# A state space block and a mixture of experts in one kernel: a start on the first rows alone, and packed expert numbers loaded in batches

## The chip, the cores and the metric

The kernel runs on one core of a Trainium2 chip. A core has TensorE (PE, matrix products), VectorE (DVE), ScalarE (ACT), GpSimd (POOL) and SyncE (SP, which issues most transfers), and they run side by side and meet at semaphores. The metric is the device time of one launch in microseconds, as a median of runs.

## What is computed

8192 rows of 128 numbers (32 sequences of 256) pass through two residual blocks.

```python
x = x + layernorm(mamba(layernorm(x)))      # D_INNER 256, D_STATE 16, convolution of 4
x = x + layernorm(moe(layernorm(x)))        # 32 experts of 128 hidden, top 4, and a shared one of 512

# mamba: x_inner, z = split(x @ W_in.T); x_conv = silu(causal_conv(x_inner))
# delta, B, C = split(x_conv @ W_x.T); delta = softplus(delta @ W_dt.T + b_dt)
# state = exp(delta * A) * state + B * x_conv ; y = sum(state * C) + x_conv * D
# out = (y * silu(z)) @ W_out.T
# moe: scores = softmax(x @ router_w.T + bias); the 4 best, renormalized
# out = sum over the 4 of score * down_e(silu(gate_e x) * up_e x) + shared expert
```

## The kernel before

Rows are worked on in 16 units of 512 rows (two sequences, four tiles of 128 rows). All is FP32 but for the B and C numbers and the selection matrix, which are split in bf16 parts. Every engine has its program written out by hand, in order, and all waits are on semaphores; there is no scheduler. The kernel has two blocks; each begins when the one before has ended on all engines.

**Setup and scan block** (lines 297 to 1224). SP issues the rows of unit 0 (s_x0), 19 weight loads (NWD, semaphore s_w, the identity idf among them), the selection matrix `sel` (1.5 MB, s_sel), the rows of units 1 to 15 in one transfer (s_xr), and from_on. TensorE waits for all of s_w and first multiplies W_x by W_dt (into wdelta, copied by ScalarE, L838). VectorE takes the moments of unit 0 (x_moments, L1166 and L1170), builds wcomb, the convolution folded into W_in (L1181), and then takes the moments of all other tiles and their mean (x_mean) before its first body. ScalarE computes the reciprocal deviations (L830, L832) in the same two steps, with body(-2) between them and all others behind the second. GpSimd makes selb, the bf16 selection (L944).

Then every engine runs body(u). A body holds the 16 chunks of unit u and the preparation of u+1 and u+2: x_norm(u+2), transposed and copied (L695, L422, L667); projections of u+1, eight passes each for two halves (L441), z (L451), B and C (L462), delta (L474); high_parts (L737, L740), first_rest on VectorE (L979), softplus. A chunk is: TensorE broadcasts B (L491), VectorE multiplies (L989) and scans (L995), ScalarE gives decays (L779), GpSimd multiplies by C (L889), TensorE sums the states (L510). Later units' normalization and routing follow inside the same bodies. Parts of 6, 6 and 4 units are routed at bodies 8, 14 and 18; from then on GpSimd scatters each unit's rows to the experts' slots with 16 indirect transfers (L135), reading them from `stage`, which is loaded from xn2_scratch by load_stage. Units 0 to 8 are scattered in this block (SCATTERED_IN_SCAN = 9).

**Expert block** (lines 1238 to the end). GpSimd scatters units 9 to 15, then gathers the experts' results of all 16 units (gather(v), 16 indirect transfers each, L1390, into one of two `rows` buffers; gather(v) waits until unit v-2 has been added). TensorE works on 88 groups of four expert tiles (ALL_GROUPS): transposes of the rows (tokens_T, L1440), gate and up (L1451), transposes of the hidden (L1465), down (L1474). Which expert a tile belongs to is a number; the four numbers of a group are packed in one integer in te_scratch. `experts(g)` loads it into a register of TensorE's sequencer (L1401), called for the next group in the middle of gate_up. Then 16 units of the shared expert, each of 4 chunks (L1417, L1419) and a down product of 32 passes (L1429). ScalarE does the silu and the copies, VectorE the products (L1622, L1633), evictions, and the additions of gathered rows (add_pick, L1663 and L1665, four steps a unit). Where an addition stands in VectorE's order is written out: units 0 to 7 from group add_group(v) = 42 + 5.7 v, units 8 to 15 from shared chunk add_chunk(v) = 1 + 7.5 (v - 8). A unit is finished by moments (L1677, L1681), the reciprocal deviation (finish_rstd, L1546 and L1548), a mean, normalizations (L1555), the residual addition (L1694) and a store. Deviations are taken in four batches of FB = 4 units.

SP's order at the start of this block is xT for two units, the stages of units 9 and 10, then the rows of the first four groups (NX = 4).

## Time and profile before

| | |
|---|---|
| median of 3 runs | 1678.6 us (1677.27 to 1679.13) |
| the profiled execution, its time | 1681.8 us |
| its span | 1679.7 us |
| mean granted TensorE clock | 0.941 |
| TensorE busy | 1454.5 us, 87% |
| VectorE busy | 1318.1 us, 78% |
| GpSimd busy | 1168.9 us, 70% |
| ScalarE busy | 867.0 us, 52% |

Times in rows are in microseconds from the start of the span. A row of the order of time has the start, the length, the engine, the line, the operation, what it writes and reads, how many instructions are merged, and in brackets how long the engine sat idle before and what released it. "issue" is idle time that no semaphore explains. SPq is SyncE issuing a transfer, PEld a weight load of TensorE. A matrix product in FP32 shows as two passes.

### The profile page before, as it was taken

The numbers are of one execution on the slowest core, as the hardware profiler recorded it, in microseconds if no ns is written. First come the engines' busy times: TensorE is split into PE (matmuls) and PEld (weight loads), VectorE is DVE, ScalarE is ACT, GpSimd is POOL, SyncE is SP. The second block draws the span as 40 slices with busy tenths as digits, with TensorE's granted clock in tenths as the row PEclk, the third lists the DMA queues.
The fourth block names the chain that finished last, engine by engine and source line by source line (L and its number), as shares of the span: only waits on it lengthen the run. The fifth ranks groups of instructions, "written<-read, shape, count | busy, mean of one in ns | idle before, by whom it ended". The sixth has DMA issues, their size and how long they took to land. (4 is left out here: it accounts for less than half of the span.)

```text
span 1679.7 us, 20019 instructions
## 1 busy us (share of the span) xinstructions
PE 1454.5 (87%) x5560; PEld 807.4 (48%) x5560; DVE 1318.1 (78%) x1925; ACT 867.0 (52%) x1574; POOL 1168.9 (70%) x764
## 2 busy tenths in 40 slices
PE   3589899989989979899899887745999999999996
PEld 1234344344444334444444423323788888876664
DVE  3599999999999999999999999952433455556665
ACT  1675586477567545675675644312344444433445
POOL 0276766676667647999999977975777776677760
PEclk8699999999999979999999978967999999999998
DMA  6133333324324313242232222265676667652331
GB/s 179 51 126 126 103 113 108 133 90 129 112 91 133 108 69 128 99 161 89 94 111 86 97 76 71 90 253 154 195 203 193 185 187 186 188 140 76 100 99 57
DMA packets 171802, 209.36 MB, mean 125 GB/s; under 512 B 17492, under 2 KB 136532, under 8 KB 163156
## 3 DMA queue, kind: packets, MB, share of 16 engines
q1 hardware_dynamic: 149556, 162.45, 31.2%
q0 software_dynamic: 16384, 33.59, 6.8%
q10 hardware_dynamic: 5760, 12.06, 2.1%
q8 instruction: 53, 0.87, 0.2%
q14 instruction: 49, 0.40, 0.1%
HBM read 130.96 MB, written 77.07 MB: 124 GB/s over the span
## 5 line engine op out<-in xcount | busy, mean ns | idle before, releaser
L889 POOL TENSOR_TENSOR ARENA<-ARENA 128x2048 f32<-128x2048 f32 x128 | 580.3, 4534 | 205.9 <-DVE ARENA L995 204.6
L995 DVE TENSOR_TENSOR_SCAN ARENA<-ARENA,RB 128x1024 f32<-128x1024 f32 x256 | 585.4, 2287 | 9.5 <-DVE RB L989 0.7
L510 PE MATMUL Y<-ARENA,idf 128*128 128x512 f32 x1024 | 509.7, 622 | 14.0 <-POOL ARENA L889 13.9
L779 ACT ACTIVATE ARENA<-dl,Aneg 128x510 f32<-128x510 f32 x512 | 337.3, 710 | 228.6 <-DVE ARENA L995 227.6
L989 DVE TENSOR_TENSOR RB<-xc,RB 128x1024 f32<-128x1024 f32 x256 | 309.4, 1208 | 7.2 <-PE RB L491 7.2
L1390 POOL DMA_INDIRECT rows<-ys_scratch,IDX x256 | 245.0, 957 | 93.9 <-issue 77.4
L135 POOL DMA_INDIRECT xs_scratch<-stage,IDX x256 | 250.3, 978 | 85.6 <-issue 69.7
L510 PEld LDWEIGHTS Y<-ARENA,idf 128*128 128x128 f32 x1024 | 198.8, 197 | 196.6 <-issue 152.0
L491 PE MATMUL RB<-bcs,selb 96*128 96x512 bf16 x512 | 159.3, 394 | 99.2 <-DVE ARENA L995 96.7
L1451 PE MATMUL PGU<-ARENA,xgT 128*128 x704 | 190.9, 395 | 10.7 <-issue 4.9
L1622 DVE TENSOR_TENSOR hg<-sg,PGU 128x512 f32<-128x512 f32 x88 | 60.5, 688 | 159.2 <-ACT sg L1519 158.2
L491 PEld LDWEIGHTS RB<-bcs,selb 96*128 96x128 bf16 x512 | 40.6, 100 | 277.4 <-DVE ARENA L995 197.8
L1519 ACT ACTIVATE sg<-PGU 128x512 f32<-128x512 f32 x88 | 52.6, 598 | 201.3 <-PE PGU L1451 201.3
L1451 PEld LDWEIGHTS PGU<-ARENA,xgT 128*128 128x128 f32 x704 | 120.4, 191 | 55.7 <-issue 45.7
L1474 PE MATMUL PY<-ARENA,hgT 128*128 x704 | 93.2, 275 | 0.0
L1633 DVE TENSOR_TENSOR hsb<-sg,PGU 128x512 f32<-128x512 f32 x64 | 43.5, 681 | 59.3 <-PE PGU L1419 48.8
L1513 ACT ACTIVATE sg<-PGU 128x512 f32<-128x512 f32 x64 | 38.0, 594 | 96.0 <-PE PGU L1417 93.8
L1641 DVE COPY yo<-PY 128x512 f32<-128x512 f32 x88 | 60.8, 691 | 32.2 <-PE PY L1474 32.2
L1474 PEld LDWEIGHTS PY<-ARENA,hgT 128*128 128x128 f32 x704 | 85.8, 192 | 0.6 <-issue 0.5
L1440 PE MATMUL PXT<-idf,xg 128*128 128x128 f32 x352 | 53.7, 276 | 22.7 <-DMA xg<-xs_scratch 22.7
L879 POOL TENSOR_TENSOR dl<-drel,dtmp 128x512 f32<-128x512 f32 x32 | 40.7, 1271 | 39.9 <-ACT dtmp L766 39.9
L1417 PE MATMUL PGU<-xT,ARENA 128*128 128x512 f32 x128 | 65.5, 593 | 0.3 <-DVE hsb L1633 0.3
(165 smaller groups left out, 1799.3 us busy)
## 6 DMA issues: line engine op xcount, KB each, us to landing
ARENA<-c_scratch SPq DMA_DIRECT2D x64, 1024.0 KB, 4.8
xs_scratch<-zrow SPq DMA_DIRECT2D x88, 256.0 KB, 6.8
xg<-xs_scratch SPq DMA_DIRECT2D x88, 256.0 KB, 3.5
ys_scratch<-yo SPq DMA_DIRECT2D x88, 256.0 KB
xn_scratch<-xn SPq DMA_DIRECT2D x16, 256.0 KB, 2.4
xn2T_scratch<-xn2T SPq DMA_DIRECT2D x16, 256.0 KB, 2.0
xs_scratch<-stage,IDX POOLq DMA_INDIRECT x256, 2.3
ARENA<-in_gate_upT ACTq DMA_DIRECT2D x1, 4096.0 KB, 15.6
```

Of the source, the lines that this page charges most:

```text
L135: pool.indirect_dma_start(xs_dram[PART_OF[v]], bass.IndirectOffsetOnAxis(ap=IDX[:, at:at + 1], axis=0), stage[v % 2][:, n // TOPK, :], Non ...
L491: t = pe.matmul(RB[k % 2][:, i * UT:(i + 1) * UT], selb[:, k // NH * NP2 + i, :], bcs[:, u % 2, :], start=True, stop=True)
L510: t = pe.matmul(Y[h][:], idf[:], state[k % H_RING][:, i * UT:(i + 1) * UT], start=False, stop=p == NPAIR - 1 and i == NP2 - 1)
L779: t = act.activation(a[:, i, :, 1:SEQ], dl[:, u % 2, h, :, 1:SEQ], ACT.Exp, scale=Aneg[:, h, n:n + 1])
L889: pool.tensor_tensor(state_pair[p % (H_RING // NH)], state_pair[p % (H_RING // NH)], Cq[n % CQ_RING][:, at_c:at_c + CW].unsqueeze(1).to_br ...
L989: dve.tensor_tensor(both, xc[:, u % 2, h, :].unsqueeze(1).to_broadcast([P, NP2, UT]), both, ALU.mult).then_inc(s_bx, 1)
L995: dve.tensor_tensor_scan(state[k % H_RING], decay[k % A_RING], RB[k % 2][:], 0.0, ALU.mult, ALU.add).then_inc(s_scan, 1)
L1390: pool.indirect_dma_start(rows[v % 2][:, n // TOPK, n % TOPK, :], None, ys_dram[q], bass.IndirectOffsetOnAxis(ap=IDX[:, at:at + 1], axis=0 ...
L1417: pe.matmul(PGU[step % 2][:, 0:UT], sgw[:, mm * P:(mm + 1) * P], xT[n % 2][:], start=True, stop=True).then_inc(s_gu, 1)
L1451: t = pe.matmul(PGU[step % 2][:, j * 2 * P:(j + 1) * 2 * P], xgT[g % 2][:, j * P:(j + 1) * P], WGU.rearrange("p e c -> p (e c)")[:, bass.d ...
L1474: t = pe.matmul(PY[o % 2][:, j * DM:(j + 1) * DM], hgT[g % 2][:, j * P:(j + 1) * P], WD.rearrange("p e c -> p (e c)")[:, bass.ds(column(es ...
L1641: dve.tensor_copy(yo[g % 2][:].rearrange("p j d -> p (j d)"), PY[o % 2][:]).then_inc(s_ev, 1)
```

## The change

It has these parts.

- Start: idf has its own semaphore s_id and is loaded first, s_w has 18 loads. The rows are loaded as unit 0, unit 1, units 2 to 8 (28 tiles, s_xa) and units 9 to 15 (28 tiles, s_xb). TensorE waits for s_id alone before body(-2); the product of W_x and W_dt (combine_delta) moves into body(-1), behind the projections. VectorE takes the mean of unit 0 at once, the moments and mean of unit 1 after the weights, the moments of the 28 tiles of s_xa before body(-1) and those of s_xb after it; the mean of all 56 tiles stands in body(0). ScalarE follows with x_rstd.
- Selection: the matrix `sel` is no longer loaded. Three 32x32 corners of the identity are, and GpSimd's copy into selb repeats each number 128 times.
- Block boundary: the stage of unit 9 is loaded at the end of the scan block. In the expert block SP issues the groups' rows first, then the stage of unit 10, then xT.
- Packed numbers: experts(first, end) loads a slice of numbers with one call. Two slices of 22 are loaded before the first transposes, one before group 22 and one before group 44.
- Additions: add_group(v) = 45 + 5.7 v.
- Finishing batches: units 0 to 4, 5 to 9, 10 to 14 and 15 in order of finishing, and the table of Exp and Ln is loaded by hand before the wait for the moments.

```diff
-            self32 = setup[0:3 * 2 * NS, 0:2 * NS * P]
+            eye3 = setup[0:3 * 2 * NS, 0:2 * NS]
...
-            NWD = 19
+            NWD = 18
+            XA, XB = 9 * TPU, TILES
...
                 sp.dma_start(X2[:, 0:TPU, :], unit_rows(x, 0)).then_inc(s_x0, 16)
+                sp.dma_start(idf[:], ident).then_inc(s_id, 16)
...
-                sp.dma_start(self32, sel).then_inc(s_sel, 16)
-                sp.dma_start(X2[:, TPU:TILES, :],
-                             x[UT:TOK, :].rearrange("(j p) d -> p j d", p=P)).then_inc(s_xr, 16)
+                sp.dma_start(X2[:, TPU:2 * TPU, :], unit_rows(x, 1)).then_inc(s_x1, 16)
+                for r in range(3):
+                    sp.dma_start(eye3[r * 2 * NS:(r + 1) * 2 * NS, :], ident[0:2 * NS, 0:2 * NS]).then_inc(s_sel, 16)
+                sp.dma_start(X2[:, 2 * TPU:XA, :], x[2 * UT:XA * P, :].rearrange("(j p) d -> p j d", p=P)).then_inc(s_xa, 16)
+                sp.dma_start(X2[:, XA:XB, :], x[XA * P:XB * P, :].rearrange("(j p) d -> p j d", p=P)).then_inc(s_xb, 16)
...
                 sp.wait_ge(s_stx, 16 * UNITS)
+                load_stage(sp, SCATTERED_IN_SCAN)
...
                     project_x(u + 1, 1, 1)
+                    if u == -1:
+                        combine_delta()
...
-                for n in range(-2, UNITS):
+                pe.wait_ge(s_id, 16)
+                body(-2)
+                pe.wait_ge(s_w, 16 * NWD)
+                for n in range(-1, UNITS):
                     body(n)
...
+                act.wait_ge(s_set, 2 + A_RING)
+                x_rstd(0, 0, TPU)
+                body(-2)
+                act.wait_ge(s_w, 16 * NWD)
+                act.activation(Apos[:], Apos[:], ACT.Exp).then_inc(s_ap, 1)
+                x_rstd(1, TPU, 2 * TPU)
                 act.wait_ge(s_an, 1)
-                for n in range(-1, UNITS):
+                body(-1)
+                x_rstd(2, 2 * TPU, XA)
+                x_rstd(3, XA, XB)
+                for n in range(UNITS):
                     body(n)
...
-                pool.tensor_copy(selb[:], self32.rearrange("p (s m) -> p s m", s=2 * NS)).then_inc(s_sel, 1)
+                pool.tensor_copy(selb[:], eye3.unsqueeze(2).to_broadcast([3 * 2 * NS, 2 * NS, P])).then_inc(s_sel, 1)
...
                     x2_moments(u - 2)
+                    if u == 0:
+                        x_mean(2 * TPU, XB, 4)
...
-                dve.wait_ge(s_xr, 16)
-                x_moments(TPU, TILES, 2)
-                x_mean(TPU, TILES, 2)
+                dve.wait_ge(s_x1, 16)
+                x_moments(TPU, 2 * TPU, 2)
+                x_mean(TPU, 2 * TPU, 2)
...
+                set_keepgoing(PARTS[0][1] * TPU)
+                dve.wait_ge(s_xa, 16)
+                x_moments(2 * TPU, XA, 3)
+                body(-1)
+                dve.wait_ge(s_xb, 16)
+                x_moments(XA, XB, 4)
...
-                return 42 + 57 * v // 10
+                return 45 + 57 * v // 10
...
-            FB = 4
-            BATCHES = UNITS // FB
+            BATCH_AT = (0, 5, 10, 15, UNITS)
+            BATCHES = len(BATCH_AT) - 1
...
+                for g in range(NX):
+                    load(g)
+                load_stage(sp, SCATTERED_IN_SCAN + 1)
                 for n in range(2):
                     load_turned(n)
-                for v in (SCATTERED_IN_SCAN, SCATTERED_IN_SCAN + 1):
-                    load_stage(sp, v)
-                for g in range(NX):
-                    load(g)
...
-                def experts(g):
+                def experts(first, end):
...
-                    return nc.values_load_multi_w_load_instructions(
-                        te_dram[g:g + 1].unsqueeze(0), engines=[mybir.EngineType.PE], min_val=0,
-                        max_val=most, skip_runtime_bounds_check_because="its four numbers are minima with NE - 1")[1][0]
+                    return zip(range(first, end), nc.values_load_multi_w_load_instructions(
+                        te_dram[first:end].unsqueeze(0), engines=[mybir.EngineType.PE], min_val=0,
+                        max_val=most, skip_runtime_bounds_check_because="its four numbers are minima with NE - 1")[1])
...
-                        if j == 1 and g + 1 < ALL_GROUPS:
-                            after = experts(g + 1)
...
+                QG = ALL_GROUPS // 4
+                es = dict(experts(0, QG))
+                es.update(experts(QG, 2 * QG))
                 tokens_T(0)
                 pe.wait_ge(s_ew, 32)
-                es = {0: experts(0)}
                 for g in range(ALL_GROUPS):
-                    es[g + 1] = gate_up(g, es[g])
+                    if g in (QG, 2 * QG):
+                        es.update(experts(g + QG, g + 2 * QG))
+                    gate_up(g, es[g])
...
                 def finish_rstd(b):
-                    mine = slice(b * FB * TPU, (b + 1) * FB * TPU)
-                    act.wait_ge(s_fmv, (b + 1) * FB)
+                    mine = slice(BATCH_AT[b] * TPU, BATCH_AT[b + 1] * TPU)
+                    act.preload_act_table_set(EXP_LN)
+                    act.wait_ge(s_fmv, BATCH_AT[b + 1])
```

## Rows read from the trace of the kernel before

**Rows 1.** Windows: stretch, length, busy of PE, PEld, DVE, ACT, POOL, clock, DMA
```profile
110.00:1080.00 970.00, 860.89 (x2447) 381.35 (x2447) 942.37 (x973) 586.37 (x1047) 736.76 (x339) 0.95 0.31 105
1150.00:1490.00 340.00, 327.07 (x2058) 272.95 (x2059) 153.66 (x305) 137.07 (x259) 246.42 (x259) 0.99 0.68 187
1500.00:1660.00 160.00, 159.66 (x731) 100.37 (x730) 104.08 (x333) 66.95 (x124) 98.42 (x102) 1.00 0.32 89
```

**Rows 2.** Order of time, from the start to the first scan
```profile
7.83 0.20 ACT L832 ACTIVATE xrs<-xln 128x4 f32<-128x4 f32 x1
...
12.32 1.43 DVE L1181 TENSOR_TENSOR wcomb<-ARENA 128x256 f32<-128x256 f32 x4 [4.92 <-DMA wbc<-in_W_xT]
...
16.45 1.64 ACT L695 ACTIVATE xn<-X,xnm,xrs 128x128 f32<-128x128 f32 x4
...
19.94 6.20 PE L441 MATMUL PA<-xnT,wcomb 128*128 128x512 f32 x8 [0.69 <-ACT xnT L667]
...
25.98 3.60 PE L441 MATMUL PB<-xnT,wcomb 128*128 128x512 f32 x8
...
33.90 11.31 DVE L1166 BATCH_NORM_STATS2 xst<-X 128x6 f32<-128x128 f32 x58 [19.60 <-DMA X<-in_x]
...
45.64 4.05 DVE L1170 BATCH_NORM_AGGREGATE xmv<-xst 128x2 f32<-128x6 f32 x60
...
60.70 0.69 DVE L979 TENSOR_TENSOR r<-PA,bcs 96x512 f32<-96x512 f32 x1 [9.02 <-ACT csb L740]
...
68.57 1.23 DVE L989 TENSOR_TENSOR RB<-xc,RB 128x1024 f32<-128x1024 f32 x1 [7.18 <-PE RB L491]
...
69.84 2.29 DVE L995 TENSOR_TENSOR_SCAN ARENA<-ARENA,RB 128x1024 f32<-128x1024 f32 x1
```

**Rows 3.** Transfers issued up to 70 us: size, us to landing (last: other rows)
```profile
ARENA<-in_sel SPq DMA_DIRECT2D x1, 1536.0 KB, 10.0
...
X<-in_x SPq DMA_DIRECT2D x1, 0.5 KB, 22.5
```

**Rows 4.** Order of time of SP, start of the expert block
```profile
1144.92 0.81 SPq L1355 DMA_DIRECT2D xT<-xn2T_scratch  x2
...
1147.18 2.52 SPq L1345 DMA_DIRECT2D xg<-xs_scratch  x4
```

**Rows 5.** Order of time of PE: first transposes, groups 86 and 87
```profile
1151.82 1.09 PE L1440 MATMUL PXT<-idf,xg 128*128 128x128 f32 x4 [22.71 <-DMA xg<-xs_scratch]
...
1487.69 2.28 PE L1451 MATMUL PGU<-ARENA,xgT 128*128 x8
...
1491.57 1.89 PE L1451 MATMUL PGU<-ARENA,xgT 128*128 x8
```

**Rows 6.** The instructions of line 1401: ns, shortest, median, longest
```profile
L1401 PEldq TENSOR_LOAD <-te_scratch x88: 470/490/954, 1151.8 to 1487.9; - x88
```

**Rows 7.** POOL: waits, two groups of the page, last gather, scatter's landing
```profile
POOL xs_scratch L135 <- DMA stage<-xn_scratch: 14.7, 3, 10.7
...
POOL rows L1390 <- DVE SH L1665: 16.2, 9, 3.7
...
L1390 POOL DMA_INDIRECT rows<-ys_scratch,IDX x256 | 245.0, 957 | 93.9 <-issue 77.4
L135 POOL DMA_INDIRECT xs_scratch<-stage,IDX x256 | 250.3, 978 | 85.6 <-issue 69.7
...
1632.62 0.95 POOL L1390 DMA_INDIRECT rows<-ys_scratch,IDX  x1 [0.30 <-issue]
...
xs_scratch<-stage,IDX POOLq DMA_INDIRECT x256, 2.3
```

**Rows 8.** Order of time: unit 15's first addition; chunk 56 on PE
```profile
1637.10 0.87 DVE L1663 TENSOR_SCALAR SH<-rows,WT 128x128 f32<-128x128 f32 x4
...
1640.05 1.02 PE L1417 MATMUL PGU<-xT,ARENA 128*128 128x512 f32 x2
```

**Rows 9.** Order of time of ACT, after the last moments
```profile
1668.27 1.28 ACT L1548 ACT_TABLE_LOAD   x1
...
1670.02 6.26 ACT L1555 ACTIVATE SH<-SH,fnm,frs 128x128 f32<-128x128 f32 x16 [0.24 <-DVE fnm L1687]
```

More of the change, by code:

```diff
@@ L404, in _, with combine_delta @@
             def _(pe):
-                pe.wait_ge(s_w, 16 * NWD)
-                for kc in range(NH):
-                    for mm in range(NH):
-                        last = pe.matmul(RB[kc][:, 0:DI], wxd[:, mm, kc * P:(kc + 1) * P], wdt[:, mm, :],
-                                         start=mm == 0, stop=mm == NH - 1)
-                    last.then_inc(s_wdm, 1)
+                def combine_delta():
+                    for kc in range(NH):
+                        for mm in range(NH):
+                            last = pe.matmul(RB[kc][:, 0:DI], wxd[:, mm, kc * P:(kc + 1) * P], wdt[:, mm, :],
+                                             start=mm == 0, stop=mm == NH - 1)
+                        last.then_inc(s_wdm, 1)
                 def transposed(f):
@@ L690, in x_norm @@
                         return
-                    act.wait_ge(s_xnm, 1 if f == 0 else 2)
+                    act.wait_ge(s_xnm, min(f, 2) + 1)
                     if f > 0:
@@ L790, in copy_xn2T, with x_rstd, combined_delta @@
                     act.activation(xn2T[:], PA[:], ACT.Copy).then_inc(s_xn2T, 1)
+                def x_rstd(i, first, end):
+                    act.wait_ge(s_xmv, i + 1)
+                    act.activation(xln[:, first:end], xmv[:, first:end, 1], ACT.Ln, bias=eps[:]).then_inc(s_xln, 1)
+                    act.wait_ge(s_xln, i + 1)
+                    act.activation(xrs[:, first:end], xln[:, first:end], ACT.Exp, scale=-0.5).then_inc(s_xrs, 1)
+                def combined_delta():
+                    for kc in range(NH):
+                        act.wait_ge(s_wdm, kc + 1)
+                        act.activation(wdelta[:, kc, :], RB[kc][:, 0:DI], ACT.Copy).then_inc(s_wdc, 1)
                 def body(u):
@@ L827, in _ @@
                 act.wait_ge(s_eps, 1)
-                for i, tiles in enumerate((slice(0, TPU), slice(TPU, TILES))):
-                    act.wait_ge(s_xmv, i + 1)
-                    act.activation(xln[:, tiles], xmv[:, tiles, 1], ACT.Ln, bias=eps[:]).then_inc(s_xln, 1)
-                    act.wait_ge(s_xln, i + 1)
-                    act.activation(xrs[:, tiles], xln[:, tiles], ACT.Exp, scale=-0.5).then_inc(s_xrs, 1)
-                    if i == 0:
-                        act.wait_ge(s_w, 16 * NWD)
-                        act.activation(Apos[:], Apos[:], ACT.Exp).then_inc(s_ap, 1)
-                        for kc in range(NH):
-                            act.wait_ge(s_wdm, kc + 1)
-                            act.activation(wdelta[:, kc, :], RB[kc][:, 0:DI], ACT.Copy).then_inc(s_wdc, 1)
-                        act.wait_ge(s_set, 2 + A_RING)
-                        body(-2)
+                act.wait_ge(s_set, 2 + A_RING)
[4 more added lines that the diff above has]
+                x_rstd(1, TPU, 2 * TPU)
                 act.wait_ge(s_an, 1)
-                for n in range(-1, UNITS):
+                body(-1)
+                x_rstd(2, 2 * TPU, XA)
+                x_rstd(3, XA, XB)
+                for n in range(UNITS):
                     body(n)
@@ L1196, in _ @@
                     dve.memset(field[:, j:j + 1], float(1 << FIELD + FIELD_BITS * j))
+                set_keepgoing(PARTS[0][1] * TPU)
[4 more added lines that the diff above has]
+                x_moments(XA, XB, 4)
                 dve.wait_ge(s_fo, 16)
                 dve.tensor_copy(from_on16[:], from_on_sb[:]).then_inc(s_rc, 1)
-                set_keepgoing(PARTS[0][1] * TPU)
-                for n in range(-2, UNITS):
+                for n in range(UNITS):
                     body(n)
+                evict_logits(UNITS - 3)
+                pick(UNITS - 3)
                 last, last_part, n = UNITS - 1, NPART - 1, PARTS[-1][1]
-                evict_logits(last - 2)
-                pick(last - 2)
                 last_residual(last - 1)
@@ L1316, in mamba_moe_kernel, with batch_of @@
             FINISHED = sorted(range(UNITS), key=finished_chunk)
-            FB = 4
-            BATCHES = UNITS // FB
+            BATCH_AT = (0, 5, 10, 15, UNITS)
+            BATCHES = len(BATCH_AT) - 1
+            def batch_of(i):
+                return max(b for b in range(BATCHES) if BATCH_AT[b] <= i)
             def moments_chunk(i):
@@ L1445, in gate_up @@
                     step = step_of_group(g)
-                    after = None
                     pe.wait_ge(s_xtc, g + 1)
```

21 lines of the change are left out of this document (11 added, 10 removed).

## The prediction

> **What bounds the kernel now.** I read the windows by stage first, then the waits of the whole span, then the order of time where a wait is long, and last the chain. In the long scan stage VectorE is busy 942 of 970 us [rows 1]; nothing that the diff touches is in there but one small VectorE instruction. So the scan stage moves as a block and the question is what lies before and behind it. Before it: VectorE waits 19.6 us for the rows of all other units, computes their moments for 15.8 us more (33.90 to 49.7), and only then does ScalarE go on with unit 0, whose own rows came long ago [rows 2, 3]. Behind it: TensorE is busy 327 of 340 us in the expert groups and all of the shared stage [rows 1], and GpSimd issues row scatters and then row gathers all the while, about 1.26 us each [rows 7]. The chain that ended last is TensorE's matmuls from 1147 us on, then a tail of ScalarE's normalizations. The reader is to see two things: the start is a wait for data nobody needs yet, and after the scan two engines are within some 30 us of each other.
>
> **The start.** Before: the first scan starts at 69.84. The path after: the 18 loads of s_w land at 12.32 as now (idf is moved ahead of them, the same bytes), wcomb takes 1.43, so TensorE can begin the projections at 13.75 instead of 19.94 [rows 2]. xn and its transposes no longer stand behind wcomb: ScalarE has the first unit's factor at 8.03, the mean follows, and from the first xn to the end of the copy it is 3.5 us now (16.45 to 19.94), so it is done by 12, hidden. The eight and eight projection passes take 9.6 us now (the first eight 6.20, the second 3.60, ending at 29.6) [rows 2]: done at 23.4. The moved combine_delta is 8 passes of half the columns, so half of 3.60, to 25.2. Then z, B/C and the first delta, 4 passes or 1.7 us each, on TensorE to 30.3; on ScalarE silu z, a table load of 1.28 [rows 9] and x_norm, 1.64, bring high_parts to 30.4, and its two copies first_rest to 31.6 against 60.70 now. From first_rest to the first scan it is 9.1 us, the same instructions after: 40.7. One thing is in the way on VectorE: after first_rest come the moments of 28 tiles, 28 x (0.195 + 0.068) = 7.4 us by the rows of 58 tiles in 11.31 and 60 aggregates in 4.05 [rows 2], and a cast, so the multiply, now at 68.57, comes at 39.8 rather than 39.5, and the scan 1.3 later. First scan at 41.1: a gain of 28.7 us. Bounds: 24 if every pass is as slow as the first eight, and 31 if all are like the second eight.
>
> What hides what: the first 28 tiles of rows (1.8 MB) must land before their moments. 5.5 MB of rows and selection landed between 12 and 33.9, 250 GB/s [rows 3]; without the 1.5 MB of selection the second unit lands at about 14, the first part at 21 and the last at 28. Their moments end at 29, before first_rest at 31.6. If that cover is gone each us late is a us. The selection: three tiny loads replace one of 10.0 us [rows 3], so GpSimd's copy from it starts some 6 us sooner than now; nobody needs it before 38, and it ended before 30 even now. Four small activations for the two later row batches and one VectorE mean stand ahead of or in body 0: 1 us of ScalarE that has 586 of 970 us busy [rows 1], nothing. On SP the loads of rows are issued ahead of the C columns as now, and SP is through with them before 32.
>
> **The block after the scan.** It starts at 1144.92 by SP's first issue [rows 4]. SP's order becomes the group's rows first (now issued at 1147.18, there for TensorE at 1151.82), then stage, then xT, so TensorE starts its first transposes at about 1148.6: 3.2 us earlier [rows 4, 5]. The stage of unit 9 is loaded ahead of the block's end, after a wait for the scatter of unit 7, behind which only end-of-block waits are queued. So GpSimd's first scatter is at 1145.3 instead of 1150.05, after a wait of 10.7, and with earlier loads its other two waits for a stage, 4.0 together, go [rows 7].
>
> **The packed numbers.** 88 times TensorE's sequencer does a load of one number, median 0.490 us, up to 0.954 [rows 6]. What it costs shows in the last group, the only one without: its eight gate/up passes take 1.89, those of the group before it 2.28 [rows 5]. Summed over groups 1 to 86, from the first pass of each to the next work on TensorE against the last group's, it is 30.6 us, 0.36 each. That goes. It comes back as four batches of 22: two before the first transposes, when TensorE waits for rows anyway, and two exposed inside the loop. No row shows a load of more than one number. Bounds: 0.49 a batch (one instruction, nothing for more numbers), and 22 x 0.954 = 21 us (22 of the slowest). I take 0.8 a batch, near the row of one, as the call is given the whole slice: hidden before the start (3.7 us of cover), and 0.6 each exposed after, 1.2 in all. TensorE's path through groups and shared work then gains 3.2 + 30.6 - 1.2 = 32.6 us.
> The Trainium skill, page "Runtime: NRT & Kernel Launch", section "Instruction fetch mechanics", says that a TENSOR_LOAD costs about 200 ns for each register, even in bulk; a batch would be 4.4 us by this. The row of one number, 0.49, is over that figure, and no row shows a bulk one.
>
> **Who sets the end then.** GpSimd. Its instructions stay the same: a gather takes (245.0 + 77.4) / 256 = 1.26 us with the idle time ahead of it that nothing explains, a scatter (250.3 + 69.7) / 256 = 1.25, and 1.26 after the scan. From 1145.3, 112 scatters x 1.26 = 141.1, to 1286.4; 256 gathers x 1.26 = 322.6, to 1609.0; landed 2.3 us later by the indirect scatter's median, 1611.3 [rows 7]. Its waits for VectorE's additions, 16.2 us now, fall to a us or so, as the additions of a unit are then done before its buffer is needed again. Now the last gather is issued at 1632.62 and the first addition of unit 15 is at 1637.10 [rows 7, 8]. TensorE alone would put that addition at 1637.1 - 32.6 = 1604.5. So VectorE waits for gathers from unit 8 on (unit 8's addition is due at 1467.6 by TensorE, its rows land at 1470.5), with TensorE behind it. After unit 15's wait VectorE adds (1.1) and writes h (0.69), and TensorE, two chunks ahead by then, goes on with the chunk that now starts at 1640.05 [rows 8]: 1611.3 + 1.9 = 1613.2, a gain of 26.9. The shift of the additions by three groups (add_group 42 to 45) keeps them behind the gathers while groups take 3.5 us. Each due time here is TensorE's of now, less 3.2 and 0.36 for each group gone by, and three groups later: due 1316.5 for unit 0 (landed 1309), 1394.1 for unit 4 (landed 1390.3), 1452.4 for unit 7 (landed 1450.5). Covers of 2 to 7 us; if they are gone the time is GpSimd's again, not more.
>
> **The last batch.** Now 16 normalizations, 6.26 us, follow the last moments, with a table load of 1.28 between Ln and Exp [rows 9]. After: the last batch has one unit, but units 10 to 14 are normalized from 1664.1 on (in the times of now), so two of their five units come before the last moments (1668.6), then Ln, Exp, and 16 normalizations again, of units 12 to 15, end at 1675.4 against 1676.3. The gain is the table load less the last moments' later place: 0.8 us. Bounds 0 and 6.
>
> **Sum.** 28.7 + 26.9 + 0.8 = 56.4. The profiled execution has a span of 1679.7 and a time of 1681.8, 3.2 above the median of 1678.6: span 1623.3, time 1625.4, median 1622.2.
>
> **Rivals.**
> (a) TensorE sets the end after all: gathers keep ahead because scatters start sooner or cost less than these rows. Against: over 256 instructions the mean is within 0.01 us of the single ones. 28.7 + 32.6 + 0.8 = 62.1: 1616.5.
> (b) Numbers cost by the number, at half of what the single load's row shows, 0.245 [rows 6]: the first passes start at 1144.9 + 10.8 = 1155.7 (3.9 late), 30.6 gained, 2 x 5.2 lost: 16.3, less than GpSimd's 26.9, so TensorE sets the end. Total 45.8: 1632.8.
> At the skill's 0.2 us a register it would be 1628.9.
> (c) A batch is 22 loads one after another at the row's 0.49: 44 before the first group hold TensorE to 1166.5 (14.7 late), and 2 x 10.6 exposed: 5.3 us lost against 30.6 gained, total gain 24.2: 1654.4. For it: every load of the trace has one number.
> (d) Slower: the same, at the row's longest, 0.954. It decides from 88p - 6.9 - 30.6 - 29.5 = 3.4, that is p = 0.80 us a number. At 0.954 it is 17 us slower: 1695.6.
> (e) The start gains less: rows land late or the passes stay slow, or VectorE's moments of 28 tiles land between first_rest and the first multiply with more than 8 us. 5 us less: 1627.
> (f) The wait at the start isn't removed (something else needs all rows). The diff has no other consumer of them before body 0: 1651. Hardly.
>
> **How the numbers follow.** Forecast 0.55; (a) 0.14; (b) 0.11; (e) 0.10; (c) 0.07; (d) 0.02; (f) 0.01. The range takes the forecast with its bounds, (a), (b) and (e): 1614 to 1633. Within 0.2%, about what a measurement of this kernel can tell from none, is 3.4 us. Only (d) ends slower: 0.02; the same 0.01; faster 0.97.
>
> **What would show it.** The first scan near 41 us; the second batch of moments ended before first_rest; TENSOR_LOAD four times (88 says (c)) and its duration; gate/up passes of 1.73 in every group but 22 and 44; GpSimd's first scatter within 1 us of the block's start and no stage waits; VectorE idle before the first additions of units 8 to 15, released by gathers, with the last gather issued some 464 us after the first scatter; TensorE's idle in the shared stage 5 to 8 us. If VectorE never waits for a gather, (a) is right and my GpSimd sum is wrong. The scan stage must keep its length; if not, something that I call untouched was touched.

## The result and the profile after

| | before | after |
|---|---|---|
| median | 1678.2 us (1677.27 to 1679.13) | 1657.1 us (1655.52 to 1658.38, 4 runs) |
| profiled execution: time, span | 1681.8, 1679.7 | 1656.3, 1654.1 |
| mean granted TensorE clock | 0.941 | 0.951 |

The ratio is 0.9874 (95% interval 0.9857 to 0.9891): 21.2 us faster, where 56.4 were forecast. The time lies above the range of 1614 to 1633.

The order of time of the start, VectorE. It answers to [rows 2].

```profile
21.94 5.51 DVE L1186 BATCH_NORM_STATS2 xst<-X 128x6 f32<-128x128 f32 x28 [3.53 <-DMA X<-in_x]
...
30.84 0.69 DVE L997 TENSOR_TENSOR r<-PA,bcs 96x512 f32<-96x512 f32 x1 [1.39 <-ACT csb L749]
31.45 5.50 DVE L1186 BATCH_NORM_STATS2 xst<-X 128x6 f32<-128x128 f32 x28
36.98 1.96 DVE L1190 BATCH_NORM_AGGREGATE xmv<-xst 128x2 f32<-128x6 f32 x28
...
38.96 1.22 DVE L1007 TENSOR_TENSOR RB<-xc,RB 128x1024 f32<-128x1024 f32 x1
40.22 2.29 DVE L1013 TENSOR_TENSOR_SCAN ARENA<-ARENA,RB 128x1024 f32<-128x1024 f32 x1
```

The first scan starts at 40.22 instead of 69.84, 29.6 us earlier. The stage behind it kept its length, as the windows show; their columns are those of [rows 1]. VectorE is busy 942.31 of 970 us, as before, and the expert block starts at 1115.08, 29.8 us earlier.

```profile
80.00:1050.00 970.00, 849.84 (x2447) 376.69 (x2446) 942.31 (x973) 586.69 (x1047) 736.31 (x339) 0.97 0.31 105
1120.00:1460.00 340.00, 312.64 (x2091) 286.83 (x2092) 154.26 (x304) 139.54 (x264) 235.27 (x248) 0.95 0.66 185
```

So all that is missing was lost in the expert block. It took 1679.7 - 1144.9 = 534.8 us before and takes 1654.1 - 1115.1 = 539.0 now. The forecast had it 26.9 + 0.8 us shorter; it is 4.2 longer. The second window shows the first sign: TensorE is idle 27 us in it, against 13 before [rows 1].

The instructions of the line that loads the numbers (shortest, median, longest in ns, first and last start). Below them stand the first load alone, the first two together (so the second took 10057 ns), and the third and the fourth alone. It answers to [rows 6].

```profile
L1430 PEldq TENSOR_LOAD <-te_scratch x4: 3652/7820/10795, 1115.1 to 1294.1; - x4
...
L1430 PEldq TENSOR_LOAD <-te_scratch x1: 5582/5582/5582, 1115.1 to 1115.1; - x1
L1430 PEldq TENSOR_LOAD <-te_scratch x2: 5582/7820/10057, 1115.1 to 1120.7; - x2
L1430 PEldq TENSOR_LOAD <-te_scratch x1: 3652/3652/3652, 1212.5 to 1212.5; - x1
L1430 PEldq TENSOR_LOAD <-te_scratch x1: 10795/10795/10795, 1294.1 to 1294.1; - x1
```

The batches take 5.6, 10.1, 3.7 and 10.8 us, 30.1 together, where I had 0.8 each. The order of time of TensorE shows what stands behind them:

```profile
1130.84 1.09 PE L1469 MATMUL PXT<-idf,xg 128*128 128x128 f32 x4 [31.57 <-issue]
1133.00 3.77 PE L1479 MATMUL PGU<-ARENA,xgT 128*128 x8 [1.07 <-ACT xgT L1558]
...
1210.14 1.89 PE L1479 MATMUL PGU<-ARENA,xgT 128*128 x8
1216.64 3.38 PE L1479 MATMUL PGU<-ARENA,xgT 128*128 x8 [2.83 <-issue]
1221.62 1.89 PE L1479 MATMUL PGU<-ARENA,xgT 128*128 x8
```

The first transposes start 15.8 us after the block's start; before, it was 6.9 [rows 4, 5]. Undisturbed groups come every 3.5 us (1221.62, 1225.11, 1228.61). From group 21 to group 22 it is 6.5 us, and from 22 to 23 it is 5.0: the passes after the idle time are slower. The granted clock (the column before the last two) shows why:

```profile
1198.70:1212.00 13.30, 13.30 (x93) 12.28 (x91) 5.52 (x8) 5.69 (x11) 10.03 (x11) 1.00 0.75 218
1216.60:1220.20 3.60, 3.56 (x12) 2.93 (x13) 0.00 (x0) 0.15 (x1) 2.69 (x4) 0.60 0.44 140
1221.60:1235.60 14.00, 14.00 (x98) 12.97 (x97) 5.52 (x8) 6.32 (x13) 7.08 (x9) 1.00 0.68 189
```

The clock was full (2.4 GHz) while TensorE was at work, 0.60 on average, so mostly the lower level of 1.2 GHz, in the 3.6 us after the batch, and full again behind. In the same way the fourth batch, ahead of group 44, gives a period of 13.8 and one of 5.0. The two batches cost the loop (6.5 - 3.5) + (5.0 - 3.5) = 4.5 and 10.3 + 1.5 = 11.8 us, 16.3 in all where 1.2 were forecast.

GpSimd's waits in the expert block and its order of time. They answer to [rows 7].

```profile
POOL rows L1419 <- DVE SH L1695: 17.6, 1, 17.6
...
POOL xs_scratch L135 <- DMA stage<-xn_scratch: 11.4, 4, 4.8
```

```profile
1115.65 2.85 POOL L135 DMA_INDIRECT xs_scratch<-stage,IDX  x1 [6.19 <-POOLq L148]
...
1267.95 0.95 POOL L135 DMA_INDIRECT xs_scratch<-stage,IDX  x1 [0.30 <-issue]
1269.21 0.97 POOL L1419 DMA_INDIRECT rows<-ys_scratch,IDX  x1 [0.31 <-issue]
...
1307.96 0.94 POOL L1419 DMA_INDIRECT rows<-ys_scratch,IDX  x1 [0.30 <-issue]
1326.52 0.94 POOL L1419 DMA_INDIRECT rows<-ys_scratch,IDX  x1 [17.61 <-DVE SH L1695]
...
1610.93 0.95 POOL L1419 DMA_INDIRECT rows<-ys_scratch,IDX  x1 [0.30 <-issue]
```

The first scatter is where it was forecast, 0.6 us into the block. But the stage waits didn't go, so the first gather is at block + 154.1 (forecast 141.5), and gather(2), the first to reuse a buffer, waits 17.6 us until unit 0 has been added. The order of time of VectorE shows when that was:

```profile
1314.63 0.87 DVE L1693 TENSOR_SCALAR SH<-rows,WT 128x128 f32<-128x128 f32 x4
...
1325.12 1.13 DVE L1695 SCALAR_TENSOR_TENSOR SH<-rows,WT,SH 128x128 f32<-128x128 f32 x4
...
1613.36 0.88 DVE L1693 TENSOR_SCALAR SH<-rows,WT 128x128 f32<-128x128 f32 x4 [5.85 <-DMA rows<-ys_scratch,IDX]
```

The four steps of unit 0 stand in groups 45 to 48, and group 45 comes late. The last row is unit 15's first addition (it answers to [rows 8]): VectorE waited 5.85 us for the last gather's rows. GpSimd does set the end, as forecast, but 33 us later than forecast: last gather at block + 495.8 against 462.8 (1609.0, less one gather of 1.26, less 1144.9). Behind it the tail is as reckoned: 43.2 us from the last gather to the end of the span; forecast were 44.3, which is 1679.7 - 26.9 - 0.8 less 1607.7. The order of time of ScalarE in the tail, which answers to [rows 9]:

```profile
1642.63 1.28 ACT L1574 ACT_TABLE_LOAD   x1
1643.93 0.30 ACT L1576 ACTIVATE fln<-fmv,eps 128x4 f32<-128x4 f32 x1
...
1644.37 6.25 ACT L1585 ACTIVATE SH<-SH,fnm,frs 128x128 f32<-128x128 f32 x16
```

Still 16 normalizations after the last moments, in spite of the short batch. The table load now lies beside the last moments instead of between Ln and Exp.

### The profile page after: what moved, and what is told of

Its sections match the earlier page's. It is cut to its first block and busy times, and to the rows that moved or that the text cites. A ratio compares the mean times of both kernels' runs of the same rounds, so it can differ in the third digit from the quotient of the medians.

```text
span 1654.1 us, 19941 instructions
## 1 busy us (share of the span) xinstructions
PE 1422.4 (86%) x5560; PEld 811.1 (49%) x5560; DVE 1320.2 (80%) x1926; ACT 861.8 (52%) x1573; POOL 1169.3 (71%) x764
## 5 line engine op out<-in xcount | busy, mean ns | idle before, releaser
L514 PE MATMUL Y<-ARENA,idf 128*128 128x512 f32 x1024 | 495.1, 607 | 15.3 <-POOL ARENA L907 15.2
L514 PEld LDWEIGHTS Y<-ARENA,idf 128*128 128x128 f32 x1024 | 195.1, 194 | 193.6 <-issue 146.9
L1479 PE MATMUL PGU<-ARENA,xgT 128*128 x704 | 171.7, 388 | 15.6 <-issue 13.0
L1479 PEld LDWEIGHTS PGU<-ARENA,xgT 128*128 128x128 f32 x704 | 129.9, 195 | 32.0 <-issue 17.0
L445 PE MATMUL PA<-xnT,wcomb 128*128 128x512 f32 x128 | 64.7, 631 | 2.1 <-DVE wcomb L1202 2.1
```

What stands on the lines that cost most here:

```text
L445: t = pe.matmul(PX[h][:].rearrange("p (b t) -> p b t", b=UB), wcomb[:, k, h * P:(h + 1) * P], xnT[:, :, k:k + SEQ], start=k == 0, stop=k = ...
L514: t = pe.matmul(Y[h][:], idf[:], state[k % H_RING][:, i * UT:(i + 1) * UT], start=False, stop=p == NPAIR - 1 and i == NP2 - 1)
L1479: t = pe.matmul(PGU[step % 2][:, j * 2 * P:(j + 1) * 2 * P], xgT[g % 2][:, j * P:(j + 1) * P], WGU.rearrange("p e c -> p (e c)")[:, bass.d ...
```

## The experiments

Medians of 4 runs (10 for the second), each beside the kernel before on the same chip, there 1681.3, 1681.2 and 1681.6 us for the three groups of kernels. The intervals of the ratios are 2 to 6 us either way.

| kernel | us | against before, us | ratio (95%) |
|---|---|---|---|
| changed kernel | 1657.1 | -21.2 | 0.9874 (0.9857 to 0.9891) |
| start_alone | 1653.3 | -28.0 | 0.9839 (0.9807 to 0.9872) |
| loads_alone | 1678.6 | -2.7 | 0.9984 (0.9974 to 0.9994) |
| single_again | 1654.8 | -26.5 | 0.9851 (0.9829 to 0.9872) |
| quads | 1636.6 | -44.7 | 0.9730 (0.9714 to 0.9746) |
| aligned24 | 1640.6 | -40.6 | 0.9758 (0.9737 to 0.9780) |
| quads_row | 1632.5 | -48.8 | 0.9703 (0.9687 to 0.9719) |
| added42 | 1647.1 | -34.2 | 0.9789 (0.9772 to 0.9805) |
| single_added42 | 1648.0 | -33.6 | 0.9799 (0.9779 to 0.9819) |
| row_added44 | 1632.5 | -49.1 | 0.9707 (0.9688 to 0.9726) |
| row_old_batches | 1637.7 | -43.9 | 0.9722 (0.9691 to 0.9752) |
| row_old_boundary | 1636.9 | -44.7 | 0.9734 (0.9714 to 0.9754) |

**The start alone.** The kernel before with the new start and selection and nothing else.

```diff
-                return 45 + 57 * v // 10
+                return 42 + 57 * v // 10
...
-                    if g in (QG, 2 * QG):
-                        es.update(experts(g + QG, g + 2 * QG))
-                    gate_up(g, es[g])
+                    es[g + 1] = gate_up(g, es[g])
```

(against the changed kernel; the block's order and the finishing batches are those of before too)

> The kernel before with the start of the change alone: rows in four loads, selection from the identity, the combined product moved. Packed numbers one by one, the old order at the block boundary, the old additions and finishing batches. Theory (the start keeps its gain, the rest of the change loses some of it): the first scan at 40.2 as in the changed kernel, the expert block as long as before (534.8 us from SP's first issue in it), so 1678.2 - 29.6 = 1648.6, 1647 to 1651. Rival (part of the start's gain is lost further on, in the scan stage or at its end): over 1654.

Measured: 28.0 us faster, first scan at 40.80, block start at 1116.57. By this the start keeps what it gained in the trace (29.6 us), within an interval of 5.5 us. It alone is 6.8 us more than the whole change brought, so the rest of the change costs.

**The loads alone.** The kernel before with the numbers in batches of 22.

```diff
-                es = {0: experts(0)}
+                es = dict(experts(0, QG))
+                es.update(experts(QG, 2 * QG))
...
-                    es[g + 1] = gate_up(g, es[g])
+                    if g in (QG, 2 * QG):
+                        es.update(experts(g + QG, g + 2 * QG))
+                    gate_up(g, es[g])
```

> The kernel before with the packed numbers in four batches of 22 alone. Theory (a batch holds TensorE's sequencer 3.7 to 10.8 us as the changed kernel's trace shows): 30.6 us gained, 8.9 lost at the first transposes and 16.3 in the loop, TensorE sets the end: about 1673, 1669 to 1679. Rival (the batches cost little, and the changed kernel loses its expert block's gain to the order of transfers and the shifted additions): 1645 to 1655.

Measured: 2.7 us faster; the four loads again span the same lengths:

```profile
L1401 PEldq TENSOR_LOAD <-te_scratch x4: 3672/7891/10337, 1145.6 to 1324.8; - x4
```

Four batches of 22 cost the kernel nearly what 88 single loads cost.

**What a load costs.** The kernel before, and behind its work loads of 1 to 32 numbers at several first numbers, twice over, first from te_scratch in DRAM and then from a copy of it in a row of SBUF. A product that uses the register stands behind each load. The outputs are those of before. It ran once.

```diff
+                SIZES = (1, 2, 4, 8, 16, 32)
+                for source in (te_dram.unsqueeze(0), te_row[:]):
+                    for again in range(2):
+                        for n in SIZES:
+                            measured(source, 0, n)
+                        for first in range(0, ALL_GROUPS, ALL_GROUPS // 4):
+                            measured(source, first, ALL_GROUPS // 4)
+                        for first in (1, 2, 6, 14):
+                            measured(source, first, 4)
```

> The kernel before with 56 more loads of packed numbers at TensorE's end, when all outputs are stored and the chip is quiet: 1, 2, 4, 8, 16 and 32 numbers from the first on, 22 from numbers 0, 22, 44 and 66, and 4 from numbers 1, 2, 6 and 14, each twice, first from DRAM and then from a row in SBUF. Each is followed by a small product that uses one number; the outputs are unchanged, and the span grows by these loads. Theory (a number has a price of its own): 22 numbers from DRAM 3.5 to 11 us, 32 more than 5, rising with the count. Rival (one round trip for all, stretched by traffic): 22 numbers under 1.5 us here. Between the two batches of the changed kernel of 3.7 and 5.6 us and those of 10.1 and 10.8, a difference by the first number's place is expected to return here if it is alignment, and to vanish if it is traffic.

Four of the loads from DRAM, each alone in its window: 4 numbers from number 0, 4 from number 1, 22 from 0, 22 from 22.

```profile
L1484 PEldq TENSOR_LOAD <-te_scratch x1: 527/527/527, 1680.4 to 1680.4; - x1
...
L1484 PEldq TENSOR_LOAD <-te_scratch x1: 1758/1758/1758, 1715.5 to 1715.5; - x1
...
L1484 PEldq TENSOR_LOAD <-te_scratch x1: 3155/3155/3155, 1688.9 to 1688.9; - x1
...
L1484 PEldq TENSOR_LOAD <-te_scratch x1: 9410/9410/9410, 1692.4 to 1692.4; - x1
```

| numbers, from | DRAM, ns (two repeats) | SBUF row, ns |
|---|---|---|
| 1, from 0 | 492, 497 | 491, 310 |
| 2, from 0 | 1160, 918 | 551, 548 |
| 4, from 0 | 527, 527 | 345, 345 |
| 8, from 0 | 972, 978 | 599, 603 |
| 32, from 0 | 3748, 3624 | 2131, 2127 |
| 22, from 0 and 44 | 3155 to 3349 | 1850 to 1852 |
| 22, from 22 and 66 | 9407 to 9607 | 5208 to 5214 |
| 4, from 1, 2, 6, 14 | 1748 to 2022 | 995 to 1011 |

Four numbers that begin at a multiple of four cost nearly what one does (0.53 against 0.49). If the first number is no multiple of four (1, 2, 6, 14, 22 and 66 were tried), each number costs nearly as one: 22 take 9.4 us, 0.43 each. From 0, 22 are five fours and two single ones: 7 steps of 0.45 are 3.2. That sorts the changed kernel's batches: they begin at 0, 22, 44 and 66, the second and the fourth at no multiple of four. The first took 5.6 at the block's start and 3.2 here. At that start GpSimd's scatters and SP's loads run too, but nothing here tells which of them lengthened it.

**The changed kernel with single loads again.**

```diff
-                    if g in (QG, 2 * QG):
-                        es.update(experts(g + QG, g + 2 * QG))
-                    gate_up(g, es[g])
+                    es[g + 1] = gate_up(g, es[g])
```

> The changed kernel with the packed numbers loaded one by one inside gate_up, as before; all else as changed. Theory: the 8.9 and 16.3 us go, the 30.6 come back, the first transposes start some 6 us after the block's start instead of 15.8, gather 2 waits less than 17.6 us; TensorE sets the end some 3 to 4 us earlier than in the kernel before, so 1678.2 - 29.6 - 4 = 1644.5, 1641 to 1648. Rival (transfers and shifted additions are the cause): 1655 or more.

Measured: 26.5 us faster than before, not 36.8. The expectation fell, and this is the run that showed a second cause. TensorE starts its groups early here (first gate/up at block + 5.7) and yet the end is no earlier than with the start alone. The trace shows GpSimd's gather(2) again in wait for unit 0's additions, 11.8 us, and VectorE, for unit 15, in wait for the last gather:

```profile
1314.78 0.94 POOL L1419 DMA_INDIRECT rows<-ys_scratch,IDX  x1 [11.80 <-DVE SH L1695]
```

```profile
1611.85 0.87 DVE L1693 TENSOR_SCALAR SH<-rows,WT 128x128 f32<-128x128 f32 x4 [5.97 <-DMA rows<-ys_scratch,IDX]
```

At 3.88 us a group, three groups are 11.6 us: by this add_group 45 instead of 42 is that wait, and the next runs test it. Four later gathers wait some 3.2 us each, so all waits for additions are 24.5 us here.

**The place of the additions.** The changed kernel with the old place, with its batches of 22 and with single loads:

```diff
-                return 45 + 57 * v // 10
+                return 42 + 57 * v // 10
```

> The changed kernel with the additions of units 0 to 7 three groups earlier, at 42 + 5.7 v as in the kernel before; batches of 22 as changed. Theory (gather 2 waits 17.6 us for the additions of unit 0, and all gathers behind it are late): gather 2 waits about 7, the gathers end some 10 us earlier, TensorE then sets the end: 8 to 10 us under the changed kernel. Rival (gathers are not what ends the block): within 2 us of it.

> The changed kernel with its numbers loaded one by one as before, and with the additions placed from group 42 as before, instead of 45. If the place of unit 0's additions is what sets the end through the third gather (my theory), the additions come three groups or 11.6 us earlier than in the kernel with single numbers and 45; the third gather can then be issued at 1303.7, two units of 20.2 us behind the first at 1263.3, against 1314.8, and GpSimd would end 11 us earlier. TensorE with single numbers is then late next: it starts its groups 5.7 us behind the block's start, against about 9.7 in the kernel with only the start changed, which ended 28.0 us under its before. So 4 us more, 32 us under the kernel before: 1649, with last gather near 1600. If the place of the additions doesn't matter, it stays at 26.5 under: 1655.

Measured: 34.2 and 33.6 us faster than before, so the one number 42 is worth 13 us (batches) and 7 us (single loads) beside 45. The second is what was expected (32), the first gained 13 where 8 to 10 were expected. In the first gather(2) waits 7.7 us instead of 17.6, in the second 1.4. In the second all waits for additions are 16.9 us instead of 24.5, 7.6 less, which is the gain:

```profile
1303.14 0.94 POOL L1419 DMA_INDIRECT rows<-ys_scratch,IDX  x1 [1.44 <-DVE SH L1695]
```

The place written for groups of 3.5 us holds GpSimd up when groups come late. With 42, batches and single loads end within 1 us of each other.

**Loads of an aligned four.** One load of four numbers in every fourth group, from DRAM:

```diff
+                        if j == 1 and (g + 1) % 4 == 0 and g + 1 < ALL_GROUPS:
+                            more = experts(g + 1, g + 5)
+                    return more
...
-                es = dict(experts(0, QG))
-                es.update(experts(QG, 2 * QG))
+                es = dict(experts(0, 4))
```

> The changed kernel with the packed numbers loaded four at a time from a multiple of four, inside gate_up of every fourth group, from DRAM: 22 loads. Theory (an aligned four costs what one does, 0.53 us; a number out of line 0.43 each; TensorE's lateness then holds the additions, and these hold gather 2): gate/up passes longer only in every fourth group, gather 2 waits under 4 us instead of 17.6, the expert block some 22 us shorter than the changed kernel's, so 1.3% under it and about 43 us under the kernel before. Rival (the block's length is set by GpSimd and the transfers, whatever the loads): within 8 us of the changed kernel.

Four batches that all begin at a multiple of four (0, 24, 48, 72):

```diff
+                FROM = (0, 24, 48, 72, ALL_GROUPS)
+                es = dict(experts(FROM[0], FROM[1]))
+                es.update(experts(FROM[1], FROM[2]))
...
-                    if g in (QG, 2 * QG):
-                        es.update(experts(g + QG, g + 2 * QG))
+                    if g in FROM[1:3]:
+                        es.update(experts(*FROM[FROM.index(g) + 1:FROM.index(g) + 3]))
```

> The changed kernel with batches that begin at multiples of four: 0 to 23, 24 to 47, 48 to 71 and 72 to 87 instead of four of 22. Theory (what made two of the four batches 10 us long is their first number's place, 22 and 66): each batch about 3.5 us, none over 5.7; the first transposes at some 8 us into the block instead of 15.8; the expert block about 16 us shorter than the changed kernel's. Rival (traffic stretches them, the place does not matter): batches of 3 to 11 us as before, time as the changed kernel within 3 us.

The same fours from a row of SBUF, which one small transfer fills at the block's start:

```diff
-                        te_dram[first:end].unsqueeze(0), engines=[mybir.EngineType.PE], min_val=0,
+                        te_row[0:1, first:end], engines=[mybir.EngineType.PE], min_val=0,
...
+                sp.dma_start(te_row[:], te_dram.unsqueeze(0)).then_inc(s_row, 16)
```

> As the kernel with four numbers at a time, but from a row in SBUF into which SP copies them at the start of the expert block. Theory (an aligned four from SBUF takes 0.345 us on the quiet chip against 0.527 from DRAM): gate/up passes of every fourth group longer by 0.1 to 0.25 us instead of 0.36, 3 to 5 us less on TensorE's path; the end moves only if TensorE sets it, so 0 to 5 us under the DRAM version. Rival (the copy delays the first rows and nothing comes back): 0 to 2 us over it.

Measured: 44.7, 40.6 and 48.8 us faster than before. The expectations of the times held; that of a wait missed narrowly, as gather(2) waits 4.3 us in quads where under 4 were expected. The loads of aligned24, then of quads_row:

```profile
L1430 PEldq TENSOR_LOAD <-te_scratch x4: 2196/4024/4745, 1116.1 to 1300.7; - x4
```

```profile
L1433 PEldq TENSOR_LOAD <-te_row x22: 328/332/522, 1117.2 to 1420.6; - x22
```

Moving the batches' borders from 22 to 24 (which leaves 16 numbers for the last batch) is worth 19 us against the changed kernel, with nothing else touched. With the fours the stage waits are gone, and what is left of the wait of gather(2), of quads_row's waits of GpSimd:

```profile
POOL xs_scratch L135 <- POOLq L148: 6.2, 1, 6.2
POOL rows L1422 <- DVE SH L1699: 2.8, 1, 2.8
```

The end still follows the gathers: unit 15's first addition waits 5.07 us for them.

**Three edits of the best version.** One group earlier for the additions; the old finishing batches with the automatic table load; SP's old order at the block's start.

```diff
-                return 45 + 57 * v // 10
+                return 44 + 57 * v // 10
```

> The kernel with aligned fours from an SBUF row, additions one group earlier (44 for 45). There the third gather still waited 2.8 us for unit 0's additions. One group is 3.5 us: the wait goes, the last gather moves from 1588.3 to about 1585.5, the time gains 2 to 3 us: 51 under the kernel before, if the end still follows the gathers. If VectorE now stands in wait for the rows of unit 1 to 7 in front of TensorE's evictions, nothing is gained or up to 3 us lost.

```diff
-            BATCH_AT = (0, 5, 10, 15, UNITS)
+            BATCH_AT = (0, 4, 8, 12, UNITS)
...
-                    act.preload_act_table_set(EXP_LN)
```

> The kernel with aligned fours from an SBUF row, with the four finishing batches of four units and the automatic table load as before. By my reckoning the last batch of one unit and the table loaded are worth 0.8 us: 48 under the kernel before instead of 48.8. If the short last batch is worth what its size suggests, it would be 5 to 6 us slower: 43 under.

```diff
-                load_stage(sp, SCATTERED_IN_SCAN)
...
-                for g in range(NX):
-                    load(g)
-                load_stage(sp, SCATTERED_IN_SCAN + 1)
                 for n in range(2):
                     load_turned(n)
+                for v in (SCATTERED_IN_SCAN, SCATTERED_IN_SCAN + 1):
+                    load_stage(sp, v)
+                for g in range(NX):
+                    load(g)
```

> The kernel with aligned fours from an SBUF row, with SP's old order at the block's start: xT for two units, the stages of units 9 and 10, then the groups' rows; the stage of unit 9 not loaded ahead of the block's end. GpSimd's first scatter then stands 5 us later behind its stage, with perhaps 4 us more of waits for the two next stages, and TensorE starts 3 us later. The end follows GpSimd, so 5 to 9 us slower: 40 to 44 under the kernel before. If TensorE set the end, only 3 slower: 46 under.

Measured against before: 49.1, 43.9 and 44.7 us faster, with 48.8 for quads_row. For the first, the medians can't tell the two kernels apart; in the traces the wait of gather(2) is gone and the block, from SP's first issue to the last addition of the residual, is 510.3 us instead of 512.2, where 2 to 3 us were expected. For the second, the medians say 4.9 us slower with intervals that overlap (one of its four executions took 2959 us and isn't counted in its ratio; the others took 1632.7, 1637.6 and 1637.7), but its block is 514.5 us, 2.3 longer. 1.15 of that is the tail, from the last down product to the last addition of the residual, 14.35 against 13.20: near the 0.8 that I had reckoned and far from 5 or 6. The rest lies before the tail and stays open. The third is 4.1 us slower by the medians and its block is 514.3 us, 2.1 longer, less than the 5 to 9 expected: the first stage wait is 11.5 us and the first gather 3.5 later in the block, but the wait of gather(2) falls from 2.8 to 0.4 us and takes most of that up.

```profile
POOL xs_scratch L135 <- DMA stage<-xn_scratch: 11.5, 1, 11.5
POOL rows L1422 <- DVE SH L1699: 0.4, 1, 0.4
```

## Why the prediction was right and where it was wrong

**The start: right.** 29.6 us against 28.7 in the trace, 28.0 measured alone. The second projection passes took 3.60, the first 5.98, and the last 28 tiles' moments lay between first_rest and the first multiply with 7.5 us; both were in the sum. The cover for the rows held, by little: VectorE waited 3.53 us for rows of units 2 to 8, began on them at 21.94 (21 forecast), and was done with them 1.4 us before it was wanted. The wait that was removed has nothing in its place, and the scan stage moved as a block.

**What the single loads cost: right.** Groups come every 3.5 us instead of 3.88, which over 86 groups is 33 us; 30.6 were forecast. The 3.88 is a mean that has some slow groups at the block's start in it; behind group 13 it is 3.84, and that makes 30. One sign was written down wrongly: passes of 1.73 us were named for every group, while the row they rest on has 1.89 [rows 5], and so have the undisturbed groups after.

**What a batch costs: wrong. This is the step that failed first.** I took 0.8 us a batch, "near the row of one, as the call is given the whole slice", between bounds of 0.49 and 21. They took 5.6, 10.1, 3.7 and 10.8. The bounds held all four; the choice near one end had no row for it. The row of one number bears on how long a load takes, not on how loads add up, so nothing in the trace stood for 0.8 rather than for 22 x 0.49 = 10.8, and the latter turned out right to within 0.8 us for the two batches that begin at no multiple of four. TensorE's first transposes were 8.9 us later in the block instead of 3.2 earlier, and the loop lost 16.3 us instead of 1.2. In these 16.3 are 3.0 us of lower clock after the idle times, a term that no step had. By these three terms TensorE gained 33 - 8.9 - 16.3 = 7.8 us; its last group starts 342.1 us into the block (1457.15) against 346.6 before, so 4.6 instead of 32.6. The last 3 us lie in two periods that aren't 3.5 long in the changed kernel either, and that the kernel before has too, inside its 3.88: the first, 5.6 us (5.5 before), and that from group 10 to 11, 5.0 us (4.7 before), in which TensorE waits 0.96 us for a product that stands behind the routing weights on VectorE. The Trainium skill, page "Runtime: NRT & Kernel Launch", section "Instruction fetch mechanics", has a load at about 200 ns for each register, even in bulk. The runs show 0.43 us a number where the first is no multiple of four, and 0.12 (3748 ns for 32) where it is. So a bulk load didn't have one price a register here, and the measured numbers decide.

**GpSimd sets the end: right as a mechanism, and its time was wrong by 33 us. This is the second step that failed.** "Covers of 2 to 7 us; if they are gone the time is GpSimd's again, not more" took GpSimd's own pace as given. It isn't: GpSimd waits for work whose place is written as a number of groups, so each us that TensorE is late can be one for GpSimd. Twice in this block. Stages of units 11 to 15 are loaded by ScalarE after groups 5, 11 and so on; the first of these is issued 40.3 us into the block instead of 33.0 before, and four stage waits of 11.4 us follow, where I had none. And unit 0's additions stand at groups 45 to 48, 17.6 us too late for gather(2), where I had a us or so. 12.6 (first gather) + 17.6 are 30.2 of the 33; some 3 us are in small waits of the other gathers. ScalarE's issues of the stages, before and after (ns, first and last start):

```profile
L128 ACTq DMA_DIRECT2D stage<-xn_scratch x5: 366/367/387, 1177.9 to 1271.5; - x5
...
L128 ACTq DMA_DIRECT2D stage<-xn_scratch x5: 366/367/387, 1155.4 to 1245.4; - x5
```

The second step would have failed without the first: single_again has no batches and still waits 11.8 us. Its groups take 3.88 us, though, not the forecast's 3.5; quads_row, whose groups take 3.5 to 3.6, waits 2.8. The forecast gave unit 0's due time from TensorE at 3.5 us a group and compared it with the landing of its rows, so VectorE's wait, but not with the time at which GpSimd wants the buffer back. By its own numbers the first gather was due at 1286.4, so gather(2) 40 us later at 1326.7, and the four steps of unit 0 from 1316.5 end some 11.7 us later, at 1328.2: 1.5 us late. A margin of nothing stood in the sum as "a us or so", with a TensorE that had to be exactly in time. aligned24 and quads show that margin at work, with gathers that wait 7.5 and 5.7 us for additions in all.

**The block's start: half right.** The first scatter came 0.6 us after the block's start and the first stage wait of 10.7 went. TensorE's 3.2 us were real, too: in quads_row, which waits for rows and not for numbers, its first transposes are 3.3 us after SP's first issue, where it was 6.9. Under the batches it couldn't show. All of SP's order is worth 4 us by the medians, 2 by the traces.

**The last batch: right in size.** 0.8 forecast, 1.15 in the tail.

**The rivals.** Nearest was (c), 22 loads one after another, 1654.4 against 1657.1, with a chance of 0.07. Its mechanism held for half of the batches, and its number came out near partly by chance: it charged 43 us of loads where there were 30, and had neither the lower clock nor the additions' place. (b) charged each number alike, at 0.245 us. The batches from 0 and 44 took 0.25 and 0.17 a number, those from 22 and 66 took 0.46 and 0.49. The Trainium skill's figure is one price a register as well, and no batch but the one from 44 was near it. (a), TensorE sets the end, fell: VectorE waited for gathers in front of eight units' additions. (e) and (f) fell with the start. (d), slower, fell.

Had both steps held, the forecast was not out of reach: with the numbers in aligned fours from SBUF the same change is 48.8 us faster, against 56.4 forecast. In that kernel's trace the last gather is still 9.7 us later in its block than forecast (472.5 against 462.8): 2.7 of it were there at the first gather, 2.5 are the wait of gather(2), and 4.5 lie in small waits of the 256 gathers, which follow each other at some 1.28 us instead of 1.26.

## What to carry to other kernels

Where no row prices a bulk form of an instruction, reckon with the count times the single one and measure before choosing the sizes; numbers for registers are best loaded in fours that begin at a multiple of four, a little at a time, from SBUF. Where an order is written as "after so many groups", each group's time is in it: an edit that makes the pace faster or slower moves the waits of engines that seem not to be touched, so for each shared buffer compare the writer's due time with the time at which it is wanted back. Test parts of a change by themselves: here the start alone beat the whole.

## What the runs showed of the hardware that I had not expected

- A load of four numbers of 32 bits that begins at a multiple of four takes 527 ns from DRAM, about as much as one (492), and less than two (918 to 1160). Begun at number 1, 2, 6 or 14 it takes 1748 to 2022.
- From SBUF the same loads take 345 ns and about 1000 ns, and 32 numbers 2.1 us against 3.6 to 3.7.
- After an idle time of some 3 to 10 us on TensorE the clock was granted at 0.60 in the next 3.6 us, and the eight passes of a group took 3.38 us instead of 1.89: a wait on this engine cost 1.5 us more than its length.
